# Stack rows at a partition step of four, and the first group's max units mixed into the second batch's projections

## What was changed

Each head dimension now has four rows in the stack (three parts and one spare row, of which two hold the shift), over all of a half's 64 partitions, and matmuls read 64 rows instead of 48 or 50; the spare rows are cleared at the start. The projection of the second batch (chunks 2 and 3), its values and the turning of the ternary weights are put as pieces between the first group's max units, one piece after every third unit, and VectorE's and ScalarE's parts of these pieces likewise. The norms of the weights are taken in bfloat16, and their load and squares come earlier. The value bias is left out of the values and added to the output bias (bv times the projection's weight); values are evicted by ScalarE. Ternarising moves from VectorE to GpSimd. The fold of the norm's weight and bias is summed on GpSimd in slots 0 to 3, with two matmuls left in the last slot. Queries and keys use two PSUM banks instead of four.

```diff
-KR = 3 * HD
-KM = KR + NP
+STEP = 4
+SHIFTS = STEP - 1
...
+FILL = [("qk", 2, 0), ("qk", 2, 1), ("qk", 2, 2), ("qk", 2, 3), ("turn", 3), ("v", 0, 1), ("v", 2, 3),
+        ("qk", 3, 0), ("qk", 3, 1), ("qk", 3, 2), ("qk", 3, 3), ("v", 4, 5), ("v", 6, 7), ("v", 8),
+        ("bias",), ("wt", 0), ("wt", 1), ("wt", 2)]
...
+EVERY = 3
+QUIET_AT = CEND[0] + 1
+NORM_AT = NS - 4
+assert len(FILL) == HG * NU // EVERY and DIAG[QUIET_AT] is None
...
+        wT = sb("wT", [P, HJ, D])
+        fold = sb("fold", [P, HJ // 2, D])
...
-        wsq = words[2][:, KD * 2 * D:2 * KD * 2 * D].rearrange("p (k n) -> p k n", k=KD)
+        wsq = words[2].bitcast(BF16)[:, 2 * KD * 2 * D:3 * KD * 2 * D].rearrange("p (k n) -> p k n", k=KD)
...
-        QK = [ps[:, 2, :], ps[:, 3, :], ps[:, 6, :], ps[:, 7, :]]
-        VV = [ps[:, 4, 0:D], ps[:, 5, 0:D]]
-        CT = ps[:, 6, 0:B * KD * MEM]
-        WT = [ps[:, 2, :].bitcast(F16), ps[:, 3, :].bitcast(F16)]
-        GAM = ps[:, 0, 0:2]
-        NORM = ps[:, 7, :]
-        CC = [ps[:, 0, 0:D], ps[:, 1, 0:D]]
+        QK = [ps[:, 2, :], ps[:, 3, :]]
+        VV = [ps[:, 6, 0:D], ps[:, 5, 0:D], ps[:, 1, 0:D]]
+        BV = ps[:, 6, 0:D]
+        CT = ps[:, 7, 0:B * KD * MEM]
+        WT = [ps[:, 0, :].bitcast(F16), ps[:, 1, :].bitcast(F16)]
+        GAM = ps[:, 4, 0:2]
+        NORM = ps[:, 4, :]
+        CC = ps[:, 7, :].rearrange("p (a d) -> p a d", d=D)
...
+            sp.dma_start(wraw, w_rows[:, :, 0:2 * D]).then_inc(qkvw_ld, 16)
+            sp.dma_start(b_row, b_attn[0:2 * D].rearrange("(o n) -> o n", o=1)).then_inc(row_ld, 16)
+            for m in range(2 * KD):
+                bias = b_attn[m * P:(m + 1) * P].rearrange("(h q o) -> q h o", h=HG, o=1)
+                sp.dma_start(bqk[:, m:m + 1], bias, allow_slow_non_contiguous=True).then_inc(bqk_ld, 16)
             sp.dma_start(wv[:, :, :], w_rows[:, :, 2 * D:3 * D]).then_inc(vw_ld, 16)
-            sp.dma_start(bv[:, :], b_attn[2 * D:3 * D].partition_broadcast(P)).then_inc(vw_ld, 16)
...
-            def group_rows(stack, b, r, place, first, last):
-
-                row = r * HALF + place
-                return stack[row:row + 3 * HD - 2:3, b * GB:(b + 1) * GB, :, first:last].rearrange("d g h t -> d (g h) t")
-
+            def group_rows(stack, b, m, place, first, last):
+
+                groups = slice(b * GB + 2 * m, b * GB + 2 * m + 2)
+                return stack[place:P - SHIFTS + place:STEP, groups, :, first:last].rearrange("q g h t -> q (g h) t")
...
+            def shift_rows(stack, r):
+
+                first = r * HALF + SHIFTS
+                return stack[first:first + STEP + 1:STEP]
...
+            def ternarise(which):
+                r2 = (raw_fc, raw_out)[which].rearrange("p a b -> p (a b)")
+                dst = (tern_fcv, tern_outv)[which].rearrange("p a b -> p (a b)")
+                pool.tensor_scalar(tern_a, r2, gam[:, 4 + which:5 + which], None, ALU.is_lt).then_inc(below, 1)
+                pool.tensor_scalar(dst, r2, gam[:, 2 + which:3 + which], None, ALU.is_gt).then_inc(below, 1)
+                pool.wait_ge(below, 2 * which + 2)
+                pool.tensor_tensor(dst, dst, tern_a, ALU.subtract).then_inc(tern_ready, 1)
+                pool.wait_ge(tern_ready, which + 1)
+
+            def context_values(b):
+
+                pool.wait_ge(v_ready, KB * b + 1)
+                pool.tensor_tensor(vst[b][0:MEM, 0, :, 0:HD], ctx_t[:, b, :].rearrange("p (h d) -> p h d", d=HD),
+                                   bv[:, :].rearrange("p (h d) -> p h d", d=HD), ALU.subtract).then_inc(vctx_ready, 1)
+
             token_deviations(0)
+            pool.memset(stq_words[:, 0:GB * T], 0.0).then_inc(cleared[0], 1)
             pool.wait_ge(norm_ready, 1)
             pool.tensor_tensor(scales[:, 0:2], norm[:, :], nhalf[:, 0:2], ALU.pow).then_inc(scale_ready, 1)
-            with pool.Fori(1, NC) as n:
-                token_deviations(n)
+            pool.memset(stk_words[:, GB * SP:NG * SP], 0.0).then_inc(cleared[1], 1)
+            token_deviations(1)
+            pool.memset(stq_words[:, GB * T:NG * T], 0.0).then_inc(cleared[1], 1)
+            pool.wait_ge(bv_ld, 16)
+            context_values(0)
+            token_deviations(2)
+            pool.wait_ge(thr_ready, 1)
+            ternarise(0)
+            token_deviations(3)
+            ternarise(1)
 
...
+            def fold_rows(dst, src, first):
+
+                half = HJ // 2
+                pool.tensor_tensor(dst[:, 0:half, :], src[:, 0:half, 0:D], src[:, half:HJ, 0:D], ALU.add).then_inc(fold_own, 1)
+                pool.wait_ge(fold_own, first + 1)
+                pool.tensor_tensor(dst[:, 0:half // 2, :], dst[:, 0:half // 2, :], dst[:, half // 2:half, :], ALU.add)\
+                    .then_inc(fold_own, 1)
+                pool.wait_ge(fold_own, first + 2)
+                pool.tensor_tensor(dst[:, 0, :], dst[:, 0, :], dst[:, 1, :], ALU.add).then_inc(w2_ready, 1)
+
+            def weights_work(g):
+
+                if g == 0:
+                    pool.wait_ge(wt_read, 2 * KD)
+                    pool.tensor_tensor(w2[:, :, 0:D], wT[:, :, :], each_row(lnw), ALU.mult).then_inc(w2_ready, 1)
+                elif g == 1:
+                    pool.wait_ge(w2_ready, 1)
+                    pool.tensor_tensor(wT[:, :, :], wT[:, :, :], each_row(lnb), ALU.mult).then_inc(w2_ready, 1)
+                elif g == 2:
+                    pool.wait_ge(w2_ready, 2)
+                    fold_rows(fold, w2, 0)
+                elif g == 3:
+                    fold_rows(wT, wT, 2)
...
+                    if s == QUIET_AT:
+                        weights_work(g)
...
+            act.wait_ge(qkvw_ld, 16)
             act.activation(wsq, wraw, ACT.Square).then_inc(squared, 1)
             act.wait_ge(row_ld, 16)
-            act.activation(b_row[1], b_row[0], ACT.Square, scale=1.0 / 16.0).then_inc(squared, 1)
+            act.activation(b_sq, b_row, ACT.Square, scale=1.0 / 16.0).then_inc(squared, 1)
+            turned_chunk(0)
+            value_tiles(0, (0, 1))
 
             act.wait_ge(ctx_full, 1)
             act.wait_ge(scale_ready, 1)
             act.activation(ctx_p[:, 0, :, :].rearrange("p m t -> p (m t)"), CT, ACT.Copy, scale=scales[:, 1:2])\
                 .then_inc(ctx_hi, 1)
+            value_tiles(0, (2, 3))
             act.wait_ge(scaled, SCALED)
-            first_parts(0)
+            for m in range(2 * KD):
+                first_part(0, m)
+            turned_chunk(1)
             absolute_sums(0)
             absolute_sums(1)
-            turned_chunk(1)
-            for n in range(1, NC - 1):
-                first_parts(n)
-                turned_chunk(n + 1)
-            first_parts(NC - 1)
-            turned_weights(0)
-            turned_weights(1)
-
-            for which, dst in enumerate((c1, c2)):
-                act.wait_ge(cc_full, which + 1)
-                act.activation(dst[:, :], CC[which], ACT.Copy, scale=(-1.0, 1.0)[which]).then_inc(cc_read, 1)
+            for m in range(2 * KD):
+                first_part(1, m)
+            turned_chunk(2)
+            value_tiles(0, range(LATE - 1, KB))
+            for kind, *what in FILL:
+                if kind == "qk":
+                    first_part(*what)
+                elif kind == "turn":
+                    turned_chunk(*what)
+                elif kind == "v":
+                    value_tiles(1, what)
+                elif kind == "wt":
+                    turned_weights(*what)
+            turned_weights(3)
...
+            dve.memset(stk_words[:, 0:GB * SP], 0.0).then_inc(cleared[0], 1)
...
+            def output_bias():
+
+                dve.wait_ge(bv_full, 1)
+                dve.tensor_tensor(bpr[:, :], BV, bpr[:, :], ALU.add).then_inc(bias_ready, 1)
...
+            def beside(count):
+
+                turn, rest = divmod(count, EVERY)
+                if rest:
+                    return
+                if turn == 1:
+                    token_statistics(3)
+                elif turn == 2:
+                    normalise_tokens(3)
+                if turn >= 2:
+                    kind, *what = FILL[turn - 2]
+                    if kind == "qk":
+                        low_part(*what)
+                    elif kind == "bias":
+                        output_bias()
+                        dve.wait_ge(bias_ready, 1)
+                        dve.memset(ACC, 0.0).then_inc(acc_clear, 1)
...
+                    if isinstance(G, int) and G == 0:
+                        beside(HG * nu + h + 1)
...
-            def fold_norm(r):
-
-                which, j = r // HJ, r % HJ
-                if j == 0:
-                    pe.wait_ge(w2_ready, which + 1)
-                lhs, rhs = (ones[:, :], w2[:, j, 0:D]) if which == 0 else (lnb_wide[:, j, :], wT[:, j, :])
-                ins = pe.matmul(CC[which], lhs, rhs, start=(j == 0), stop=(j == HJ - 1))
-                if j == HJ - 1:
-                    ins.then_inc(cc_full, 1)
+            def fold_norm():
+
```

(198 more changed lines are left out.)

72 lines of the change are left out of this document (35 added, 37 removed).

## The computation

```python
x = x + _L0_xattn_ref(_layernorm(x, axis=-1), ctx_1024, W_attn, b_attn, W_proj, b_proj)
x = x + _L0_ffn_ref(_layernorm(x, axis=-1), W_fc, ln_w, ln_b, W_proj_ffn)
# attention, 16 heads of 16:
q, k, v = jnp.split(x @ W_attn + b_attn, 3, axis=2)
k, v = concat([mem_k, k]), concat([mem_k, v])   # the context as it is, with no bias
att = softmax(where(full_mask, q @ k.T / sqrt(16), -inf))
y = (att @ v) @ W_proj + b_proj
# feed-forward:
h = layernorm(gelu(x @ absmean(W_fc).T), ln_w, ln_b)
out = h @ absmean(W_proj).T                      # absmean: -1, 0 or 1 against the mean of |W|
```

## Where the time went without the edit

| | |
|---|---|
| time, median of 3 | 505.57 us (502.47 to 507.3) |
| the profiled execution's own time | 503.63 us |
| its span in the trace | 501.9 us |
| mean granted TensorE clock | 0.918 |
| busy: PE (TensorE) | 430.9 us, 86% |
| busy: DVE (VectorE) | 356.6 us, 71% |
| busy: ACT (ScalarE) | 252.0 us, 50% |
| busy: POOL (GpSimd) | 129.0 us, 26% |

### One profiled run, no edit

The page is one execution under the profiler, slowest core; times in us unless marked ns, Lnnn a source line. Parts: engine busy times, 40 slices in busy tenths (PEclk is TensorE's granted clock), DMA queues, the critical chain, the costliest instruction groups (busy, mean ns, idle before and its releaser), DMA issues.

```text
span 501.9 us, 8382 instructions
## 1 busy us (share of the span) xinstructions
PE 430.9 (86%) x2566; PEld 189.9 (38%) x2566; DVE 356.6 (71%) x1194; ACT 252.0 (50%) x335; POOL 129.0 (26%) x243
## 2 busy tenths in 40 slices
PE   2786986799899898999999989987689899898985
PEld 1343643333222222222222222221234677656655
DVE  5164684967799998998999999993035838578262
ACT  1215321300677876877878787878567013050230
POOL 4000000300212313122231221313226317182240
PEclk9987999855599999998999999999799989998898
DMA  6329959400000100001000000000541404000001
GB/s 230 139 47 148 168 88 127 41 1 0 3 22 2 44 2 23 23 2 44 1 24 24 23 22 2 29 27 24 153 119 42 117 22 144 25 21 10 11 21 42
DMA packets 23407, 25.81 MB, mean 51 GB/s; under 512 B 4843, under 2 KB 18565, under 8 KB 23238
## 3 DMA queue, kind: packets, MB, share of 16 engines
q1 hardware_dynamic: 23366, 25.33, 22.2%
HBM read 12.10 MB, written 6.42 MB: 37 GB/s over the span
## 4 chain that ended last, share of the span: by engine, by line
PE 48%; issue 23%; DVE 13%; POOL 6%; DMA 4%; ACT 3%; SPq 1%; DVEq 0%; POOLq 0%; ACTq 0%
PE ps L1121 16%; PE ps L1164 12%; DVE junk L869 7%; PE ps L1250 7%; PE ps L1183 4%; PE ps L1075 4%; PE ps L1239 3%; DVE mpart L869 2%; DMA stq<-r_scr 2%; POOL stq L611 2%; POOL probs L601 2%; DMA stk<-parts 1%; ACT probs L713 1%; POOL stq L555 1%; PE ps L1140 1%
## 5 line engine op out<-in xcount | busy, mean ns | idle before, releaser
L869 DVE CUSTOM_DVE_ANT_0 junk<-ps,window 128x512 bf16<-128x512 f32 (+3 forms) x448 | 219.8, 544 | 23.7 <-PE ps L1121 21.1
L713 ACT ACTIVATE probs<-ps,scales 128x1024 f32<-128x1024 f32 (+4 forms) x224 | 186.8, 884 | 57.0 <-PE ps L1183 56.2
L1121 PE MATMUL ps<-stk,stq 48*128 48x512 f16 (+3 forms) x448 | 126.4, 350 | 22.3 <-DVE mpart L869 17.1
L576 POOL TENSOR_SCALAR_AFFINE_SELECT probs<-probs 128x256 f32<-128x256 f32 (+3 forms) x160 | 58.5, 369 | 199.9 <-ACT probs L713 198.7
L1183 PE MATMUL ps<-stq,stk 50*128 50x512 f16 (+4 forms) x448 | 101.3, 337 | 5.7 <-ACT probs L713 5.5
L1164 PE MATMUL ps<-probs,vst 128*17 128x512 f32 (+5 forms) x896 | 95.8, 501 | 0.2
L1121 PEld LDWEIGHTS ps<-stk,stq 48*128 48x128 f16 x448 | 36.8, 95 | 155.2 <-DVE mpart L869 146.1
L1250 PE MATMUL ps<-w,stk 128*128 128x257 f32 x256 | 63.4, 409 | 4.4 <-DVE stk L980 3.4
L1250 PEld LDWEIGHTS ps<-w,stk 128*128 128x128 f32 x256 | 52.3, 206 | 14.3 <-DVE stk L980 4.2
L869 DVE DVE_READ_ACCUMULATOR2_ANT mpart<- 128x1 f32 x448 | 37.0, 83 | 0.1
L729 ACT ACTIVATE stk<-ps 128x512 f32<-128x512 f32 x32 | 19.0, 596 | 35.5 <-PE ps L1239 35.5
(11 more groups left out here) (112 smaller groups left out, 329.8 us busy)
## 6 DMA issues: line engine op xcount, KB each, us to landing
x_a<-in_x SPq DMA_DIRECT2D x8, 512.0 KB, 6.7
y_scr<-ystage SPq DMA_DIRECT2D x16, 256.0 KB, 2.0
stq<-parts SPq DMA_DIRECT2D x24, 128.0 KB, 5.1
stk<-parts SPq DMA_DIRECT2D x24, 128.0 KB, 7.1
stq<-y_scr SPq DMA_DIRECT2D x8, 256.0 KB
stq<-r_scr SPq DMA_DIRECT2D x8, 256.0 KB
out<-stk SPq DMA_DIRECT2D x8, 256.0 KB, 2.1
probs<-in_L_ffn_W_fc SPq DMA_DIRECT2D x1, 1024.0 KB, 5.0
```

Of the source, the lines that this page charges most:

```text
L576: pool.affine_select(out=part, in_=part, compare_op=ALU.is_ge, fill=0.0, base=tok + a + MEM - P * j, pattern=[[0, 2], [1, dw]], channel_mu ...
L713: act.activation(probs[(NS * g + s) % PB][0:rows, 2 * k:2 * k + 2, 0:w], SC[k][0:rows, :, 0:w], ACT.Exp, scale=scales[0:rows, 3:4]).then_i ...
L869: dve.tensor_tensor_reduce(junk[local % MXB][:, 0:w], MX[local % MXB][:, 0:w], window[:, start:start + w], 1.0 / SHIFT, LOWEST, ALU.add, A ...
L1121: pe.matmul(MX[local % MXB][:, 0:w], stq[rows, G, h // 2, qi * P:(qi + 1) * P], stk[rows, G, h // 2, key:key + w], start=True, stop=True). ...
```

## On the chip

New time over old: 1.0046, so close to no change.

The changed kernel takes 506.01 us (median of 20; 503.69 to 510.18) against 503.8 us before: the ratio is 1.0046, 95% interval 1.0026 to 1.0066. A forecast gain of 34 us came out as a loss of half a per cent. The profiled execution's own time is 503.69 us.

The account below looks back on a forecast made before the run. Ahead of the slots, 32 fold matmuls at a granted clock of 0.50, not VectorE, were taken to set the pace. Slots 33 us earlier, clock 3, held masks plus 2: 505.6 - 33 - 3 + 2 = 471.6 us, range 460 to 486.

Parts of the forecast that it names:

- the clears (4 us each) fit before the chunks on idle GpSimd: Prologue: GpSimd's clears of the stacks, 4 us each, were to fit before the chunks; no term in the sum.
- The start of the mixed stretch: Ahead of the slots: the first batch's values were estimated to end at 46 us instead of 58.
- The scales of the weights: Prologue: bfloat16 norms, with the weights squared before the first turned chunk, were to bring the scales about 7 us forward.
- The size of the mixed stretch: Before the slots: VectorE and TensorE wait for each other with three banks, put at 46 us; slots start near 92 to 93.
- The rival that was named: Mixed stretch: TensorE granted 0.50 throughout, stretch about 80 us, held-back masks 6 us, time 510 us; no chance of its own.
- The fold work on GpSimd between the masks: Four slots: GpSimd's fold pieces of 3.6 us between masks may hold masks back, plus 2 us.
- The better clock at the start of the slots: Start of the slots: no longer at a granted clock of 0.58, worth 3 us.
- Partition step four: Placements into the stack: same bytes in packets of the same size, so no change.

## Looking back

### Why the forecast was wrong, point by point

The forecast was 471 us: the row maxima of the first group start at 46 us, the mixed stretch (these maxima with the second batch's projections between them) takes 46 us, and the slots, with the scores, start near 92 instead of 126 us. The measured outcome, no gain (506.0 against 503.8 us), has two causes, and both are in the order of the work, not in what it computes. The main one: GpSimd's new long instructions held VectorE's tensor_scalar instructions; the worst of these holds made 15.44 us of a normalisation of 1.38 us, on the way to the scores. With GpSimd's ternarising of the weights put after the last normalisation, and besides it only a wait for rows that had long been issued, the kernel takes 485.6 us, 20 us less. With the clears moved as well it takes 482.2 us. The second: the sync queue let the third chunk's load wait behind clears and context rows; put ahead of them, on top of the other two orders, the kernel takes 467.9 us, 14 us less again. What the queue's order is worth with the holds still in place was not tried.

The boundaries in the traces (first row maximum, first score matmul, and the stretch between), and the median time, in us:

| | first maximum | first score | stretch | time |
|---|---|---|---|---|
| before | 88.15 | 126.85 | 38.7 | 503.8 |
| forecast | 46 | 92 to 93 | 46 | 471 |
| the change | 66.59 | 133.77 | 67.2 | 506.0 |
| ternarising after the last normalisation | 66.74 | 113.21 | 46.5 | 485.6 |
| the clears after what they stood over | 64.09 | 131.63 | 67.5 | 502.2 |
| both of these | 63.49 | 110.48 | 47.0 | 482.2 |
| both, and the third chunk's load ahead in the queue | 49.91 | 96.39 | 46.5 | 467.9 |

- **The step that failed: "the clears (4 us each) fit before the chunks on idle GpSimd", and the mixed stretch summed from VectorE's and TensorE's work alone.** GpSimd was taken as an engine whose work costs nothing to the others because it has idle time, and its ternarising was not priced at all. The clears, in which GpSimd zeroes the stacks, were as short as forecast (3.5 to 3.8 us), but each stood over a scaling or normalising on VectorE. The ternarising took two times 15 us and stood over the last chunk's normalisation: four instructions of 0.41 us stretched to 15.44 us, after a wait of 4.38 us for a small GpSimd instruction queued behind the first half. These two and a held 128x4 instruction (1.35 us for 0.17) make 14.06 + 4.38 + 1.18 = 19.6 us; the stretch shrank by 20.7 us when GpSimd's ternarising was put later.
- **The Trainium skill has this rule**: the page SBUF — State Buffer, section Who interferes with whom, says that a VectorE tensor_scalar in its two-port mode and a GpSimd instruction share one pair of ports, and that the second to start is blocked until the first has ended. The trace agrees in what it can show: 76.95 to 92.39 us held beside GpSimd's 76.91 to 91.92 us, and 1.38 us without it; neither the ports nor the mode is in a trace.
- **The start of the mixed stretch was put at 46 us and came at 66.6.** Of these 20.6 us, the clears make 3.2 (66.74 to 63.49 us with the ternarising moved in both), the queue's order 13.6 (63.49 to 49.91), and 3.9 us are left as an estimate that was too short. The forecast had looked at engines and not at the queue: the context rows now wait for all the clears, and the third chunk's load is issued inside the first chunk's placement, behind them. Most of these 13.6 us are no delay against the kernel before, which has the load behind the context rows too:

```profile
35.51 0.39 SPq L364 DMA_DIRECT2D x_a<-in_x  x1
...
44.18 1.41 DVE L764 BATCH_NORM_STATS2 stats<-x_a 128x6 f32<-128x256 f32 x4 [0.33 <-DVE gam L825]
```

There VectorE comes to that chunk at 43.85 us and need not wait for the load. With both of GpSimd's orders changed the load is issued at 37.22 us, only 1.7 us later, but VectorE is ready for it at 30.15 us. So the forecast moved the demand forward and left the supply where it was. The scales of the weights, forecast 7 us sooner, came 4.8 us sooner (18.83 instead of 23.62 us, by the first scaling of the weights) and 8.1 us sooner (15.56 us) without the hold.

- **The size of the mixed stretch was right once the long holds were gone**: 46 us forecast, 46.5 to 47.0 measured. It keeps that length with three banks and two query/key banks, so these are no cause of the loss.
- **The rival that was named, TensorE waiting so often that it is granted 0.50 throughout the mixed stretch, did not happen as told.** The clock was 0.50 from 80 to 90 us, but TensorE was idle there: the low clock followed the wait. It made the first query/key tile after the wait longer, 3.78 us for the usual 1.99. From 100 to 130 us the clock was 1.00.
- **The fold work on GpSimd between the masks was priced at 2 us and cost nothing that shows**: with it and without it, slots of the changed kernel are 29.97 us apart.
- **The better clock at the start of the slots, priced at 3 us, did not come.** In the 5 us after the first score matmul the granted clock was 0.50 in both kernels, and up to its second eviction slot 0 took 36.1 us before and 35.6 us after. From the first score matmul to the last eviction the changed kernel does take 5.8 us less, but not for the reason forecast: 5.3 us of it fell after slot 0, mostly in two slots where the kernel before was granted 0.95 and in the last, where it was granted 0.89; the changed one was granted 1.00 in all of these. The last slot, 30.0 us here, took 32.3 to 34.2 us at 0.95 to 0.90 in the traces with GpSimd's ternarising moved, so that part is luck.
- **Partition step four was put at no change.** The time from issue to landing of a placement fell from 5.1 and 7.1 us to 2.6 and 2.1 us by the page's medians, but the placements also met other traffic; no run isolates the step, so its own effect stays open.

### What to carry to other kernels

Before work is given to an "idle" GpSimd, list which VectorE instructions run beside it: here a tensor_scalar from SBUF to SBUF waited for the whole GpSimd instruction (0.41 us became up to 5.55), while a row maximum that reads PSUM, or bn_stats, did not; so order long GpSimd work behind the chain's tensor_scalars, with a wait if need be. When a new wait is put into an in-order DMA queue, look at what is queued behind it. When work is moved forward, look also at when the load it needs is issued. A few VectorE instructions with a busy time ten times their usual one, beside a busy GpSimd and an idle TensorE, are the sign to look for.

### What the runs showed of the hardware

- Held instructions seem to pass one at a time. The longest normalising instruction of the changed kernel lasted 5.55 us, and the four took 15.44 us, which is close to what the three GpSimd instructions beside them (5.44, 5.45 and 4.04 us) and one free normalising instruction (0.41 us) add up to, 15.34 us: so where one GpSimd instruction ended, one held instruction went through, and the next was held again. Adding up GpSimd's time gives the loss here, not adding up VectorE's.
- Which instructions are held: tensor_scalar 128x256 float32 from SBUF to SBUF (0.41 us alone), and one of 128x4. These kept their length: the row maximum (0.69 us for 512 columns) beside GpSimd's tensor_scalar and tensor_tensor; the low part from PSUM (0.75 us) and bn_stats (1.40 us for four) beside its tensor_scalar and, with the clears moved, beside a clear. One more form shows a hold, at the end of both kernels: a scalar_tensor_tensor of 128x256 with its tensors in SBUF took 0.48 us alone and 1.19 to 1.26 us beside GpSimd's tensor_tensor.
- GpSimd's tensor_scalar over 2048 columns, float32 to float16, took 5.45 us; the same comparison took VectorE 1.27 us in the kernel before. GpSimd's clear of 4416 columns took 3.79 us, about as long as VectorE's of as many (3.74 us).
